# A fused mixing, attention and expert kernel: operands laid out beforehand, folded halves turned and added on VectorE, and down-projections in groups of six and five

### What is the reference?

```python
def reference(x, txt, gamma, ...):            # x (8, 1, 1024, 64), txt (8, 77, 64)
    x = x.reshape(8, 1024, 64)
    q, k, v = x @ tWq + tbq, x @ tWk + tbk, x @ tWv + tbv
    y = (gamma * (q @ k.T)) @ v @ tWo + tbo   # per batch; gamma (1024, 1024)
    h = where(y >= 0, y, prelu_a * y)
    h = concatenate([h, txt], axis=1)         # (8, 1101, 64)
    n = layernorm(h)
    h = h + softmax((n @ aWq.T) @ (n @ aWk.T).T / 8) @ n
    u = layernorm(h)
    r = rmsnorm(u) * ln1_w                    # 4 heads, 2 key heads, of 16
    u1 = u + causal_attention(rope(r @ wq.T), rope(r @ wk.T), r @ wv.T) @ wo.T
    f = rmsnorm(u1) * ln2_w
    weights = normalized top 2 of softmax(f @ router_w.T)     # 8 experts
    out = sum over e of weights[:, e] * (silu(f @ w1[e].T) * (f @ w3[e].T)) @ w2[e].T   # hidden 170
    return h + u1 + out
```

### Which lines change?

The host hands over x, gamma and the weights already turned, and packed in few arrays, so the setup has no transposes and x is loaded twice, one copy for each half of the partitions, and split in place. The three places that used `fold` transpose all 128 columns instead, and VectorE adds the two halves (in the first attention it also forms the negated sum of the columns 1 to 63). The output bias of the mixing goes into ScalarE's copy. Routing weights are turned once for each of two parts, all tiles in one transpose, in place of a transpose for each tile; `w_rows` is laid out by tile, so that the broadcast reads rows of 128 elements. The down-projections of a chunk go in two groups, of six and five tiles. In the last batch VectorE does every second multiplication by the routing weights in place of POOL. The list of turns and the distances between the sides are new. The diff, cut to its core:

```diff
+        def load_x(sp, b):
+            for h in range(2):
+                sp.dma_start(x_rows[C * h:C * h + C, :], x[b:b + 1, :, :].rearrange("a c t -> (a c) t")).then_inc(x_in, 16)
 
...
+            sp.dma_start(stage, tok_w.rearrange("p (a c) -> p a c", a=2)).then_inc(p_tok, 16)
+            sp.dma_start(flat[:, 0:512], tok_a).then_inc(p_tok, 16)
+            load_x(sp, 0)
...
-        S_NAMES = ["gates"] * (2 * NTI) + ["consts", "heads"] + ["rows"] * 6 + ["down"] * 2 + ["ready"]
-
-        SETUP_BEFORE = {0: 4, 12: 4, 13: 1, 14: 1, 15: 1, 16: 1, 17: 1, 18: 1, 19: 1, 20: 1, 22: 1, 23: 1, 24: 1, 25: 1, 26: 1, 27: 1, 28: 1, 29: 1, 30: 1, 33: 1, 60: 1}
...
+        S_NAMES = ["consts", "heads"] + ["rows"] * 6 + ["ready"]
...
-        def setup_tensor(pe, banks):
-            sr = Lender(banks, "s", 0)
-            for n in range(2 * NTI):
-                t, h = n // 2, n % 2
-                k = sr.next()
-                pe.wait_ge(p_g[t % 4], 16 * (t // 4 + 1))
-                banks.fill(k, p_gc, n + 1)
-                for i in range(4):
-                    m = pe.transpose(PS[:, k, tile(i)], gate_rows[t % 4][:, tile(4 * h + i)], ident[:, :])
-                m.then_inc(p_gt, 1)
...
-            yield "split"
-            yield "split"
-            pe.wait_ge(x_split, upto(x_split, 2))
+            for name in ["split"] * 2 + ["turn"] * 2:
+                yield name
+            if b == 0:
+                first_products(pe, banks)
+                pe.wait_ge(p_dv, 1)
             for c in range(2):
-                k = xr.next()
-                banks.fill(k, x_cols, upto(x_cols, c + 1))
-                for t in range(4):
-                    m = pe.transpose(PS[:, k, tile(t)], hi_lo_of(hi_lo, 4 * c + t), ident[:, :])
-                m.then_inc(x_turned, 1)
-                yield "turn"
-            if b == 0:
-                pe.wait_ge(p_dv, 3)
-            for c in range(2):
-                pe.wait_ge(x_cols, upto(x_cols, c + 1))
+                pe.wait_ge(x_lo, upto(x_lo, c + 1))
...
                                       start=(i == h), stop=(i >= NTI - 2)).then_inc(mixed, 1)
                 yield "mix"
             yield "rows"
-            k = xr.next()
-            banks.fill(k, y_biased, upto(y_biased, 1))
-            for t in range(NTI):
-                if t % 4 == 0:
-                    pe.wait_ge(y_cols, upto(y_cols, t // 4 + 1))
-                m = pe.matmul(PS[:, k, C * t:C * t + C], yT[:, tile(t)], fold[:, :], start=True, stop=True)
-            m.then_inc(y_turned, 1)
+            if b == 0:
+                pe.wait_ge(p_id, 16)
+                pe.wait_ge(p_consts, 1)
+                pe.wait_ge(p_heads, 1)
+            for c in range(2):
+                k = xr.next()
+                pe.wait_ge(y_cols, upto(y_cols, c + 1))
+                banks.fill(k, y_added, upto(y_added, c + 1))
+                for t in range(4):
+                    m = pe.transpose(PS[:, k, tile(t)], yT[:, tile(4 * c + t)], ident[:, :])
+                m.then_inc(y_turned, 1)
             yield "rows"
 
...
                 for t in range(3):
-                    m = pe.matmul(PS[:, k, 66 * t:66 * t + C + 1], oT[:, tile(3 * c + t)], fold_a[:, :],
-                                  start=True, stop=True)
+                    m = pe.transpose(PS[:, k, tile(t)], oT[:, tile(3 * c + t)], ident[:, :])
                 m.then_inc(av_turned, 1)
...
+            act.wait_ge(x_in, upto(x_in, 48))
             for c in range(2):
-                k = xr.next()
-                act.wait_ge(x_turned, upto(x_turned, c + 1))
-                act.activation(xb[:, half(c)], PS[:, k, :], ACT.Copy).then_inc(x_cols, 1)
-                yield "turn"
+                act.activation(xb[:, half(c)], x_rows[:, half(c)], ACT.Copy).then_inc(x_hi, 1)
+                yield "split"
...
-            dve.tensor_tensor(r(hi_lo[:, 0:NTI, 1, :]), xin, hi_lo[:, 0:NTI, 0, :], ALU.subtract).then_inc(x_split, 1)
             yield "split"
             for c in range(2):
-                xr.next()
+                dve.wait_ge(x_hi, upto(x_hi, c + 1))
+                dve.tensor_tensor(xb[C:P, half(c)], x_rows[C:P, half(c)], f(xb[C:P, half(c)]), ALU.subtract).then_inc(x_lo, 1)
                 yield "turn"
...
                 yield "mix"
             yield "rows"
 
-            k = xr.next()
-            dve.wait_ge(y_turned, upto(y_turned, 1))
-            dve.tensor_tensor(xin, PS[:, k, :].rearrange("p (t c) -> p t c", t=NTI), every(bo_row[:, :], NTI), ALU.add)\
-                .then_inc(y_biased, 1)
-            dve.wait_ge(y_biased, upto(y_biased, 1))
+            for c in range(2):
+                k = xr.next()
+                dve.wait_ge(y_turned, upto(y_turned, c + 1))
+                o = PS[:, k, :].rearrange("p (t h c) -> p t h c", t=4, h=2)
+                dve.tensor_copy(xin[:, 4 * c:4 * c + 4, :], o[:, :, 0, :]).then_inc(y_half, 1)
+                dve.wait_ge(y_half, upto(y_half, c + 1))
+                dve.tensor_tensor(xin[:, 4 * c:4 * c + 4, :], xin[:, 4 * c:4 * c + 4, :], o[:, :, 1, :], ALU.add)\
+                    .then_inc(y_added, 1)
+            dve.wait_ge(y_added, upto(y_added, 2))
             step(dve.tensor_scalar(vt, xin, 0.0, a_c[:, 0:1], ALU.min, ALU.mult))
             done()
...
                 cs = slice(3 * c, 3 * c + 3)
                 k = xr.next()
                 dve.wait_ge(av_turned, upto(av_turned, c + 1))
-                o = PS[:, k, 0:3 * 66].rearrange("p (t n) -> p t n", t=3)
-                step(dve.reciprocal(rden[:, cs, :], o[:, :, 64:65]))
-                done()
+                o = PS[:, k, 0:CW].rearrange("p (t h c) -> p t h c", t=3, h=2)
                 if c:
 
                     dve.wait_ge(h2_rows, upto(h2_rows, c))
-                dve.tensor_tensor(att, o[:, :, 0:C], rden[:, cs, :].broadcast_to([P, 3, C]), ALU.mult).then_inc(av_rows, 1)
+                step(dve.tensor_copy(att_s[:, :, 1:C + 1], o[:, :, 0, :]))
+                done()
+                dve.tensor_tensor(att_s[:, :, 1:C + 1], att_s[:, :, 1:C + 1], o[:, :, 1, :], ALU.add).then_inc(av_rows, 1)
                 dve.wait_ge(av_rows, upto(av_rows, c + 1))
+                dve.tensor_reduce(att_s[:, :, 0], att_s[:, :, 1:C], AX.X, ALU.add, negate=True)
+                step(dve.reciprocal(rden[:, cs, :], att_s[:, :, C:C + 1]))
+                done()
+                step(dve.tensor_tensor(att, att_s[:, :, 0:C], rden[:, cs, :].broadcast_to([P, 3, C]), ALU.mult))
+                done()
                 if b and c == 0:
...
-                            pool.wait_ge(p_gc, NTI if n == 0 else 2 * NTI)
+                        if b == 0 and n < NTI:
+                            pool.wait_ge(p_g[n], 16)
                         pool.wait_ge(moved, upto(moved, n + 1))
                         pool.tensor_tensor(ring[:, n % 6, :], ring[:, n % 6, :], gT[:, n % NTI, half(n // NTI)], ALU.mult)\
...
                 pe.wait_ge(w_split, upto(w_split, part.n + 1))
+                k = vr.next()
+                banks.fill(k, w_cols, upto(w_cols, part.n + 1))
+                pe.transpose(PS[0:NE * part.m, k, 0:P], flat3(wt[:, part.ts, :]), ident[:, :]).then_inc(w_turned, 1)
                 for c in part.chunks:
-                    k = vr.next()
-                    banks.fill(k, w_cols, upto(w_cols, c + 1))
-                    for t in range(3):
-                        m = pe.transpose(PS[0:NE, k, tile(t)], wt[:, 3 * c + t, :], ident[:, :])
-                    m.then_inc(w_turned, 1)
                     yield "turn"
 
...
-                    if g == 3:
+                    if g == 5:
                         banks.fill(YO, e_copy, upto(e_copy, c + 1))
-                    if g % 4 == 3 or g == NG - 1:
-
-                        pe.wait_ge(e_hid, upto(e_hid, v + 1))
-                        for i in range(g // 4 * 4, g + 1):
+                    if g in (5, NG - 1):
+
+                        if b < B - 1:
+                            pe.wait_ge(e_hid, upto(e_hid, v + 1))
+                        else:
+                            pe.wait_ge(e_hid, upto(e_hid, v // 2 + 1))
+                            pe.wait_ge(e_hid_v, (v + 1) // 2)
+                        for i in range(0 if g == 5 else 6, g + 1):
...
             pe.wait_ge(e_copy, upto(e_copy, c + 1))
             banks.fill(k, e_rows, upto(e_rows, c + 1))
             for t in range(3):
-                m = pe.matmul(PS[:, k, C * t:C * t + C], oT_y[:, tile(3 * c + t)], fold[:, :], start=True, stop=True)
+                m = pe.transpose(PS[:, k, tile(t)], oT_y[:, tile(3 * c + t)], ident[:, :])
             m.then_inc(e_turned, 1)
             yield "back"
...
                 k = yr.next()
                 dve.wait_ge(hr_done, upto(hr_done, c // 2 + 1))
                 dve.wait_ge(e_turned, upto(e_turned, c + 1))
-                dve.tensor_tensor(hn_y[:, cs, :], PS[:, k, 0:3 * C].rearrange("p (t n) -> p t n", t=3),
```

(139 more changed lines are left out.)

228 lines of the change are left out of this document (65 added, 163 removed), and 14 rows, old and new, of the table TURNS_OF_A_BATCH.

### What does the profiler show before the change?

The page is one execution under the profiler, slowest core; times in us unless marked ns, Lnnn a source line. Parts: engine busy times, 40 slices in busy tenths (PEclk is TensorE's granted clock), DMA queues, the critical chain, the costliest instruction groups (busy, mean ns, idle before and its releaser), DMA issues.

```text
span 1388.6 us, 22776 instructions
## 1 busy us (share of the span) xinstructions
PE 1264.9 (91%) x8011; PEld 924.0 (67%) x8011; DVE 951.5 (69%) x2107; ACT 726.4 (52%) x1456; POOL 606.5 (44%) x624
## 2 busy tenths in 40 slices
PE   4686989899998999999999999999999999998876
PEld 3464657676776767676776767677676767666554
DVE  2444766796759867697658967597668967598253
ACT  3333356554665456554656456564656446552642
POOL 1601441466217651457216662367315652262244
PEclk9988999999999999999999999999999999999998
DMA  5100000320013100230012200230002200130032
GB/s 163 36 0 9 1 1 1 82 89 14 10 36 96 54 9 1 76 92 18 9 36 85 64 9 1 59 99 27 9 20 91 75 9 1 47 105 26 9 100 83
DMA packets 65384, 60.81 MB, mean 44 GB/s; under 512 B 30456, under 2 KB 64184, under 8 KB 65272
## 3 DMA queue, kind: packets, MB, share of 16 engines
q1 hardware_dynamic: 64120, 55.17, 13.9%
q10 hardware_dynamic: 1152, 4.19, 0.9%
HBM read 56.79 MB, written 2.55 MB: 43 GB/s over the span
## 4 chain that ended last, share of the span: by engine, by line
PE 63%; DVE 13%; issue 7%; ACT 6%; POOL 5%; DMA 4%; SPq 2%; POOLq 0%; DVEq 0%; ACTq 0%
PE PS L698 13%; PE PS L699 11%; PE PS L1326 6%; PE PS L1382 6%; PE PS L1364 5%; PE PS L837 4%; PE PS L759 4%; PE PS L1469 4%; PE PS L693 4%; DMA ring_y<-w_rows 3%; DVE ring_y L1820 2%; DVE nmp_y L1618 2%; ACT ring_y L1519 2%; POOL ring_y L1931 2%; DVE region L1169 2%
## 5 line engine op out<-in xcount | busy, mean ns | idle before, releaser
L1931 POOL TENSOR_TENSOR ring_y<-ring_y 128x384 f32<-128x384 f32 (+3 forms) x264 | 271.8, 1045 | 202.6 <-DVE ring_y L1820 139.6
L1519 ACT ACTIVATE ring_y<-PS 128x668 f32<-128x668 f32 (+5 forms) x288 | 182.2, 669 | 88.5 <-PE PS L1364 87.8
L1584 ACT ACTIVATE ring_y<-PS 128x384 f32<-128x384 f32 (+3 forms) x264 | 124.2, 476 | 147.0 <-PE PS L699 140.1
L1279 POOL TENSOR_TENSOR ring<-ring,gT 128x512 f32<-128x512 f32 x128 | 162.8, 1291 | 84.9 <-ACT ring L912 84.2
L1618 DVE TENSOR_REDUCE nmp_y<-PS 128x2 f32<-128x736 f32 (+4 forms) x176 | 168.9, 990 | 40.6 <-PE PS L1331 21.7
L698 PE MATMUL PS<-fT,w_s 128*128 128x384 f32 (+2 forms) x528 | 184.9, 352 | 1.2 <-DVE ring_y L1820 0.8
L699 PE MATMUL PS<-fT,w_s 128*128 128x384 f32 (+2 forms) x528 | 173.7, 331 | 0.0
L1820 DVE TENSOR_TENSOR ring_y<-PS,ring_y 128x384 f32<-128x384 f32 (+3 forms) x264 | 136.8, 530 | 38.8 <-ACT ring_y L1584 35.2
L1326 PE MATMUL PS<-kT,qT 128*128 128x368 f32 (+5 forms) x480 | 144.0, 380 | 10.3 <-DVE ring_y L1820 5.5
L1364 PE MATMUL PS<-qT,kT 128*128 128x334 f32 (+2 forms) x576 | 138.0, 333 | 5.3 <-ACT ring_y L1519 3.3
L698 PE MATMUL PS<-qa,ka 128*128 128x384 f32 (+2 forms) x344 | 133.9, 391 | 1.2 <-ACT qb L941 0.6
(11 more groups left out here) (239 smaller groups left out, 2593.8 us busy)
## 6 DMA issues: line engine op xcount, KB each, us to landing
ring_y<-w_rows SPq DMA_DIRECT2D x48, 192.0 KB
ring_y<-w_rows SPq DMA_DIRECT2D x24, 167.0 KB
ring_y<-w_rows SPq DMA_DIRECT2D x16, 189.0 KB
ring_y<-w_rows SPq DMA_DIRECT2D x16, 186.0 KB
ring_y<-w_rows SPq DMA_DIRECT2D x16, 135.0 KB
ring_y<-w_rows SPq DMA_DIRECT2D x16, 132.0 KB
ring_y<-w_rows SPq DMA_DIRECT2D x16, 129.0 KB
qp<-in_L_tok_d_gamma_batched ACTq DMA_DIRECT2D x4, 512.0 KB, 4.4
```

Of the source, the lines that this page charges most:

```text
L1279: pool.tensor_tensor(ring[:, n % 6, :], ring[:, n % 6, :], gT[:, n % NTI, half(n // NTI)], ALU.mult)\
L1519: act.activation(heads_of(u // 2)[0:key, :, p, keep:WIDTH[c]], PS[0:key, k:k + 2, keep:WIDTH[c]], ACT.Exp, scale=HD ** -0.5).then_inc(bx_e ...
L1584: act.activation(ring_y[0:GW[g], u % 4, 0:wide], PS[0:GW[g], k, 0:wide], ACT.Silu).then_inc(e_silu, 1)
L1931: pool.tensor_tensor(hid[0:gw, u % HIDS, 0:wide], ring_y[0:gw, u % 4, 0:wide], hid[0:gw, u % HIDS, 0:wide], ALU.mult)\
```

### How fast was the old version?

| | before |
|---|---|
| time, median of 3 runs | 1391.33 us (1387.99 to 1393.51) |
| profiled execution | 1390.31 us |
| its span | 1388.6 us |
| PE busy | 1264.9 us (91%) |
| PE weight loads busy | 924.0 us (67%) |
| VectorE busy | 951.5 us (69%) |
| ScalarE busy | 726.4 us (52%) |
| POOL busy | 606.5 us (44%) |
| DMA | 60.81 MB in 65384 packets |

### What happened to the run time?

The kernel now needs 8.4% more time.

The changed kernel is slower: 1507.36 us, median of 4 runs (1502.31 to 1509.69), against 1389.66 us of the kernel before; the ratio is 1.0838, with a 95% interval of 1.0797 to 1.0880. That is 117.7 us more. The profiled execution took 1505.32 us.

The account below looks back on a forecast made before the run. The prediction took PE to bound the kernel between the ends (154.22 us busy in 160 us); 24 + 5 + 20 + 3 + 3 = 55 us saved from 1391 us gave 1336 us, between 1305 and 1368 us.

Parts of the forecast that it names:

- the sides drain a little earlier: End of the kernel: the five sides finish sooner, counted within 3 us saved there.
- fewer boundaries: Down-projections: one group boundary less in each of 24 chunks may give 0.2 us each, 5 us.
- The prediction's own argument for the other way: Ring: late-freed slots make 8.13 us loads stall POOL, then PE; 5 us per chunk, 120 us, 1456 us; slower had chance 0.06.
- The start: Setup: mixing result of batch 0 at about 38 us, not 57.68, 20 us saved; 33 weight transposes gone, about 3 us.
- The removed transposes: Each batch: eight x and seven of nine routing-weight transposes leave PE; 3 us a batch counted, 24 us in all.
- VectorE has room for the work put on it: Each batch: VectorE takes some ten small operations more without cost, being busy 118.75 of 160 us.
- That turning the halves gives PE nothing: Change from `fold` to transposes: no gain, 272 ns for a fold matmul against 284 to 315 ns for a transpose.
- The end: Last batch: VectorE takes half the multiplications and sides drain earlier, but larger groups free slots later; 3 us saved.

### Why was the prediction wrong?

The forecast was 1336 us, 55 us faster; measured were 1507.4 us, 117.7 us slower. It took the new order of turns as neutral and the rest as removed work. The largest single cause is the new schedule, the list of turns that interleaves the batches: put alone into the kernel before, it makes it 106.7 us slower (1495.5 us). The late and slow loads of the routing weights, from groups of six and five and from rows of 512 bytes, come beside it. In the changed kernel the three costs overlap: with list, groups and row length all put back it takes 1403.2 us, so the three together cost 104.2 us. Put back alone, the list brings 33.3 us, the row length 50.8 us and the groups 25.6 us. Averaged over all orders in which they can be put back, the list has 44 us of the 104.2, the rows of 512 bytes 34 us and the groups of six and five 26 us (for the list: it brings 33.3 us when put back first, 61.9 us when last, 19.2 us after the rows alone and 53.1 us after the groups alone, and the first two count a third each, the others a sixth).

- **The list of turns was never costed.** This is the first step that failed: a term put at nothing without a reason. The prediction said of it only that the sides drain a little earlier. In the middle of the kernel before, PE had 5.8 us of slack in 160 us, so there was little room for a wait that the order adds. With the new list alone PE's idle time grew by 53.8 us and its busy time by 51.9 us for the same matmuls, at a mean granted clock of 0.958 in place of 0.981. The new list starts the experts' silu while exponentials of the first attention are still to come: 46 table loads of 1283 ns in place of 32, and down-projections that PE reaches before POOL has multiplied (48.1 us of waits in place of 20.9 with the list alone). How much of the list's cost is the table loads and how much the rest of the order was not tried.
- **Groups of six and five: a gain of 5 us was forecast for fewer boundaries; they cost.** On the kernel before they alone cost 64.2 us (1452.7 us), and 34.1 us on the changed kernel with the old list and long rows. With the new list and long rows they cost nothing: there four, four and three are 8.5 us slower. The prediction's own argument for the other way, a slot of the ring that comes free one step before its next use, so that POOL and then PE wait for the load, had this mechanism right. It left out a second wait: with these groups PE also waits for VectorE's multiplication of the experts, 14.3 us on the kernel before and 25.2 us in the changed kernel, in place of 1.4 us. The size of that argument, 5 us in each of 24 chunks, 120 us, was too large: in each of the first six batches PE waited 4.8 to 5.6 us for POOL at the group of five in one chunk, and not in all three.
- **The layout of the weights in DRAM was not costed at all.** A row in three pieces of 512 bytes raises the time to issue fifteen loads from 11.65 to 20.00 us. Put back alone, the long rows bring 50.8 us (1456.5 us); with the old list and groups of four, four and three the short ones cost 25.5 us, with the new list and those groups 16.7 us. The nine small stores a batch that write long rows, in place of two, are part of this comparison.
- **The start: 23 us were forecast, about 1 us came.** The prediction had 64 gate transposes of 348 ns; the trace has 32 of 348 ns and 32 of 276 ns. They did go, but the first gate multiplication of POOL starts at 28.4 us, not 15: ScalarE's first split of x waits for the txt load, which lands at 16.28 us behind the other loads, and the small weights are split on VectorE after it. POOL's 16 multiplications do then run almost without a gap, as the prediction had it. The result of the mixing is turned at 55.3 us, against 57.7 before. With the three costs put back the first output is stored at 350.8 us, against 351.6.
- **The removed transposes: 24 us were forecast, none reached the end.** The eight batches lost the 11.6 us of busy time of the x transposes and 7.7 of the 12.2 us of the weight transposes, 19.3 us, near the forecast. But in the kernel with the three costs put back the distance between outputs is 161.0 us against 158.2. Between the stores of batches 0 and 5 PE is busy for less time than before and idle for more, 49.8 us in place of 28.3 (start:end, length, busy us of PE, PE's weight loads, VectorE, ScalarE and POOL, PE clock, DMA; first the kernel before, then this one):

```profile
351.55:1142.60 791.05, 762.71 (x4940) 560.32 (x4940) 588.00 (x1286) 447.46 (x901) 378.21 (x380) 1.00 0.15 43
```

```profile
350.76:1155.53 804.77, 755.01 (x4739) 543.55 (x4735) 618.68 (x1366) 443.57 (x890) 374.32 (x381) 0.99 0.15 45
```

  VectorE is busy 1013.4 us over the run in place of 951.5, and PE waits 13.2 us for VectorE to split x, where it waited 3.3 us for that before. The wait of PE at the projections in that kernel (us in total, times, longest us):

```profile
PE PS L568 <- DVE xb L908: 13.2, 12, 1.5
```

  The second step that failed is that removed PE work shortens a schedule that is otherwise kept, and that VectorE has room for the work put on it. What is left of the change, with the halves added and x split on VectorE, x loaded twice and the new last batch, was not taken apart; which of these costs the 13.2 us stays open.
- **That turning the halves gives PE nothing was wrong.** The prediction compared one matmul with one transpose: 272 ns for a product with the stacked identities, 284 to 315 ns for a transpose of 128 columns. The durations were right (282 to 286 ns a transpose were measured), but the trace has two matmuls for each such product and one for each transpose: 416 of them became 208, and PE's busy time at the three places fell from 55.9 to 33.9 us. With the 19.3 us above this makes 41.3 us of busy time taken from PE in the batches, and with the three costs put back the kernel is still 13.2 us slower.
- **The end: 3 us of gain were forecast, and it became slower.** The last batch takes 118.4 us after the one before it, against 98.3, and 116.0 with only the rows of 512 bytes left, but 100.6 with only the groups of six and five left. With short rows the last batch took 116.0 to 118.4 us whatever the list and the groups, so there the short rows are the cause. In the changed kernel the chain through it has six loads of the ring, 35.7 us, where the kernel before has three, 26.2 us.

### What carries over to other kernels?

With PE 96% busy in the steady state, the order in which the work is interleaved was worth more here than a few per cent of removed work: a change of the order has to be costed like a change of the work, at the places where two sides meet on ScalarE's tables, on POOL or on one DMA queue. A ring that a DMA refills must be judged by the moment at which its slot comes free and by the time in which the queue takes the loads, not by bytes alone. Undo parts one by one and also together: groups and row length put back together brought 42.3 us, less than the 50.8 us of the row length alone. And count the matmuls of a group in the trace against the products in the code before two kinds are compared by the time of one.

### What did the runs show of the hardware?

- **The queue of SP took the same bytes more slowly in more pieces.** Fifteen broadcast loads took 20.00 us to issue with rows of 512 bytes and 11.65 us with rows of 1536 bytes. With 512-byte pieces a single issue of a broadcast load took up to 5.8 us, with 1536-byte pieces up to 2.0 us. The Trainium skill, in "DMA: Bandwidth & Descriptors", section Specifications, gives 512 bytes as the least transfer for line rate. By that figure alone the short rows would be no slower than the long ones; between kernels that differ in the rows the runs show 16.7 to 50.8 us, so the measurement decides.
- **VectorE waited through four instructions of POOL.** Beside POOL's gate multiplications an addition on VectorE of 288 elements a partition took 4.99 us, and its group 3805 ns in the mean; in the kernel before the same group took 446 ns, and with the groups of four, four and three or the old list put back 458 and 545 ns, so groups and order decide whether the two meet. First VectorE, then POOL in the changed kernel (start us, us, engine, line, what):

```profile
1004.81 4.99 DVE L1107 TENSOR_TENSOR hi_lo_u<-region 128x288 f32<-128x288 f32 x1
```

```profile
1004.76 1.02 POOL L1822 TENSOR_TENSOR ring_y<-ring_y 80x384 f32<-80x384 f32 x1
1005.74 3.75 POOL L1153 TENSOR_TENSOR ring<-ring,gT 128x512 f32<-128x512 f32 x3
```

  VectorE ends 0.3 us after the last of these four. This agrees with the exclusive lock on a shared port pair that the Trainium skill describes in "SBUF — State Buffer", section SBUF: two separate sides, though there it is held for one instruction, and here VectorE waited until the fourth had ended. VectorE's next multiplication of the experts began at 1010.11 us, and PE was idle for 1.56 us until it had ended.
- **A pause can cost twice.** In the changed kernel PE idled 5.62 us and then took 4.10 us for ten down-projection matmuls, against 2.15 us elsewhere. The window over it (PE busy first; the granted clock is the third number from the end):

```profile
968.80:978.80 10.00, 5.12 (x15) 2.23 (x16) 4.29 (x6) 4.56 (x10) 3.96 (x4) 0.66 0.41 105
```

  A mean of 0.66 says that PE ran part of this stretch at 1.2 GHz and part at 2.4 GHz. Not every pause does this: with the new list alone in the kernel before, eight such matmuls took 2.83 us at a granted clock of 0.50 after 2.70 us of idle time, but in the kernel before they took 1.51 us at 1.00 after 2.65 us, at 1344.28 us. The list alone added about as much busy time (51.9 us) as idle time (53.8 us) for the same matmuls.
- **Table loads.** Each load of ScalarE's tables took 1283 ns, as the Trainium skill states in "ScalarE: Activation LUTs", section What ACT_TABLE_LOAD costs; the drain of about 1380 ns that the page adds does not show: with the new list alone in the kernel before, an activation ends at 946.26 us, a load runs from 946.28 to 947.56 us and the next activation starts at 947.57 us.
